# Sixteen-bit limits, the place of two maxima and the output store in a quantised feed forward

**Trace summary.** The page is one execution under the profiler, slowest core; times in us unless marked ns, Lnnn a source line. Parts: engine busy times, 40 slices in busy tenths (PEclk is TensorE's granted clock), DMA queues, the critical chain, the costliest instruction groups (busy, mean ns, idle before and its releaser), DMA issues.

```text
span 3123.3 us, 45859 instructions
## 1 busy us (share of the span) xinstructions
PE 2588.6 (83%) x18381; PEld 1885.0 (60%) x18381; DVE 1775.8 (57%) x4202; ACT 1043.0 (33%) x2389; POOL 516.3 (17%) x532
## 2 busy tenths in 40 slices
PE   6899898899999788886459959999965898987783
PEld 3666556544488687563348857888733777744542
DVE  5555433476401686648611136766567777769656
ACT  2333310132210233223311115555441566524344
POOL 3222200000121100002020023223201333311000
PEclk8999898899999777987669979999976999988686
DMA  3100000222210231000086721111002112100000
GB/s 120 27 24 25 28 6 1 93 68 71 73 59 21 90 108 62 1 2 1 22 310 250 259 81 54 47 47 54 29 0 103 54 62 62 47 31 3 3 0 14
DMA packets 46964, 188.15 MB, mean 60 GB/s; under 512 B 6400, under 2 KB 20512, under 8 KB 42144
## 3 DMA queue, kind: packets, MB, share of 16 engines
q1 hardware_dynamic: 45216, 181.03, 17.0%
q0 software_dynamic: 1536, 4.20, 0.4%
HBM read 174.94 MB, written 9.18 MB: 59 GB/s over the span
## 4 chain that ended last, share of the span: by engine, by line
PE 67%; DVE 18%; ACT 7%; issue 5%; POOL 2%; DMA 1%; DVEq 0%; SPq 0%; POOLq 0%; ACTq 0%
PE bank L521 54%; PE bank L2962 2%; PE bank L531 1%; ACT weights L2991 1%; PE bank L661 1%; PE bank L979 1%; PE bank L2043 1%; PE bank L1297 1%; PE bank L4019 1%; DVE stats L598 1%; ACT L_xattn_scratch L1028 1%; DVE L_xattn_parts L3348 1%; PE bank L3281 1%; DVE L_xattn_scratch L1986 1%; DVE L_attn_scratch L2521 1%
## 5 line engine op out<-in xcount | busy, mean ns | idle before, releaser
L521 PE MATMUL bank<-L_xattn_parts 128*128 128x258 f32 (+1 forms) x2304 | 415.7, 335 | 29.0 <-DVE L_xattn_parts L3348 12.8
L521 PEld LDWEIGHTS bank<-L_xattn_parts 128*128 128x128 f32 x2304 | 344.8, 194 | 84.1 <-issue 43.5
L3089 POOL TENSOR_SCALAR weights<-weights,L_xattn_scratch 128x257 f32<-128x257 f32 x256 | 234.5, 935 | 485.6 <-DVE L_xattn_scratch L3032 485.6
L521 PE MATMUL bank<-L_ffn_scratch,weights 128*128 128x512 f32 (+2 forms) x548 | 233.3, 585 | 0.0
L521 PE MATMUL bank<-L_ffn_scratch 128*128 128x128 f32 (+4 forms) x1396 | 211.2, 305 | 11.3 <-DVE L_ffn_scratch L3612 10.7
L521 PEld LDWEIGHTS bank<-L_ffn_scratch 128*128 128x128 f32 (+3 forms) x1396 | 176.8, 184 | 39.2 <-issue 17.3
L2991 ACT ACTIVATE weights<-bank,L_xattn_scratch 128x257 f32<-128x257 f32 x256 | 118.5, 474 | 202.6 <-DVE L_xattn_scratch L3027 202.5
L521 PE MATMUL bank<-weights,L_xattn_scratch 128*128 128x512 f32 (+2 forms) x420 | 173.2, 559 | 13.9 <-DVE L_xattn_scratch L1180 10.7
L521 PEld LDWEIGHTS bank<-L_ffn_scratch,weights 128*128 128x128 f32 (+1 forms) x548 | 103.9, 199 | 128.9 <-issue 128.6
L521 PE MATMUL bank<-L_xattn_scratch 128*128 128x64 f32 (+3 forms) x928 | 160.6, 329 | 24.9 <-ACT L_xattn_scratch L1034 16.6
L521 PE MATMUL bank<-L_ffn_more_parts,L_ffn_parts 128*128 128x512 f32 x768 | 176.5, 392 | 0.0
(11 more groups left out here) (505 smaller groups left out, 4844.1 us busy)
## 6 DMA issues: line engine op xcount, KB each, us to landing
L_ffn_scratch<-in_s_Wgu SPq DMA_DIRECT2D x23, 2144.0 KB, 8.8
L_xattn_scratch<-in_ctx SPq DMA_DIRECT2D x54, 579.0 KB, 3.8
weights<-in_s_eW SPq DMA_DIRECT2D x32, 512.0 KB, 3.8
L_xattn_scratch<-in_ctx_twice SPq DMA_DIRECT2D x22, 579.0 KB, 3.7
XN<-in_s_eW SPq DMA_DIRECT2D x32, 256.0 KB, 2.8
L_xattn_scratch<-in_ctx SPq DMA_DIRECT2D x32, 193.0 KB, 2.4
weights<-in_ctx_twice SPq DMA_DIRECT2D x10, 579.0 KB, 3.7
weights<-in_ctx SPq DMA_DIRECT2D x10, 579.0 KB, 3.8
```

Source lines behind the costliest of these rows:

```text
L521: done = pe.e.matmul(out, lhsT=l, rhs=r, start=first and i == 0, stop=stop and i == n - 1)
L3089: g.e.tensor_scalar(p, p, total, None, ALU.mult).then_inc(*g.did("weights_divided"))
```

**Timings so far.**

| | before |
|---|---|
| median of 3 runs | 3122.63 us (3120.43 to 3124.44) |
| profiled execution: time; span | 3124.58 us; 3123.3 us |
| TensorE matmul busy, whole span | 2588.6 us (83%) |
| VectorE busy | 1775.8 us (57%) |
| ScalarE busy | 1043.0 us (33%) |
| granted TensorE clock, mean | 0.877 |
| 3020 to 3040 us: TensorE, VectorE, ScalarE busy | 20.00, 13.01, 14.95 us |
| 3040 to 3060 us: the same | 0.97, 19.61, 11.46 us |
| 3060 to 3080 us: the same | 1.91, 17.24, 17.87 us |

**Computes.**

```python
def act_qdq(x):
    qmax = 2.0 ** (ACT_BITS - 1) - 1.0          # ACT_BITS = 16
    scale = jnp.maximum(jnp.max(jnp.abs(x)) / qmax, 1e-12)
    return jnp.clip(jnp.round(x / scale), -qmax - 1.0, qmax) * scale

def fixed_qdq_u16(x):
    scale = 1.0 / 65536.0
    return jnp.clip(jnp.round(x / scale), 0.0, 65535.0) * scale
...
x = act_qdq(x)
up = act_qdq(x @ lpbq_dequant(w_up).T)
gate = act_qdq(x @ lpbq_dequant(w_gate).T)
sig = fixed_qdq_u16(jax.nn.sigmoid(gate))
gate = act_qdq(gate * sig)
o = act_qdq(gate * up)
return o @ lpbq_dequant(w_down).T
...
x = x + _L3_ffn_ref(_layernorm(x, axis=-1), L3_ffn_w_gate, L3_ffn_w_up, L3_ffn_w_down)
```

**Modification.** The limits of the 16-bit roundings are left out, so that each rounding is one VectorE pass where it was two (three where a limit stood on each side); the limits of the sigmoid stay. The largest token value is taken from the normalised tokens ahead of their transpose. The gate's largest value is spread before the first up projection. ScalarE copies the chunks of up, and VectorE takes their largest values, by the list `UP_STEPS`; the scale of up is made one step ahead of the last gate step. A one-column Sigmoid stands ahead of the copies of gate. ScalarE's order of the conversions of up and gate differs. The result is stored in two transfers of four token tiles each, each after its own adds.

```diff
--- before.py
+++ after.py
@@ -3952,7 +3952,12 @@
 L3F_BANKS = 7
 
 
+
+UP_STEPS = (0, 1), (1, 2), (2, 4), (4, 5), (5, 6), (6, 6)
+
+
 def l3_ffn(c):
+
 
     m = l3_ffn_memory(c)
     l3_ffn_pe(c, m)
@@ -3972,7 +3977,8 @@
     m.scale = [(c.tmp(1), c.tmp(1)) for _ in range(5)]
     m.unit, m.both = c.tmp(1), c.tmp(1)
     m.up, m.gate = (c.tmp(L3F_HC * NT).rearrange("p (f n) -> p f n", f=L3F_HC) for _ in range(2))
-    m.x_parts, m.parts = c.tmp(4), [c.tmp(L3F_HC) for _ in range(4)]
+    m.x_parts, m.parts = c.tmp(2), [c.tmp(L3F_HC) for _ in range(4)]
+    m.table = c.tmp(1)
     m.sig = [c.tmp(NT) for _ in range(3)]
     m.bank = lambda n: n % L3F_BANKS
     return m
@@ -3995,7 +4001,7 @@
         for n in ns:
             o, h = divmod(n, 2)
             b = m.bank(2 * L3F_HC * call + n)
-            pe.wait_ge(at("x_rounded", 3 * h + 2), free.get(b))
+            pe.wait_ge(at("x_rounded", 2 * h + 1), free.get(b))
             mm(pe, B[b], [(w[:, k, o * P:(o + 1) * P], c.XT[:, k, h * HALF:(h + 1) * HALF]) for k in range(DC)]
                ).then_inc(*pe.did("projected"))
             free[b] = at("act_projected", 2 * L3F_HC * call + n)
@@ -4006,11 +4012,8 @@
     largest_pe(c, m.largest[0], 3, 0)
     pe.wait_ge(at("weights_flipped", len(m.flips) - 1))
     project(m.turned["gate"], 0, range(2 * L3F_HC))
-    project(m.turned["up"], 1, range(2))
-    largest_turn_pe(c, m.largest[1], L3F_BANKS, 1)
-    project(m.turned["up"], 1, range(2, 3))
-    largest_spread_pe(c, m.largest[1], L3F_BANKS, 1)
-    project(m.turned["up"], 1, range(3, 2 * L3F_HC))
+    largest_pe(c, m.largest[1], L3F_BANKS, 1)
+    project(m.turned["up"], 1, range(2 * L3F_HC))
     for i in (2, 3, 4):
         largest_pe(c, m.largest[i], L3F_BANKS, i)
     for f in range(L3F_HC):
@@ -4053,22 +4056,32 @@
     flips(range(4))
     turn_act(c, c.XT)
     flips(range(4, len(m.flips)))
+    a.e.activation(m.table, c.const("ones")[:, 0:1], ACT.Sigmoid).then_inc(*a.did("act_step"))
     for n in range(2 * L3F_HC):
         copies(m.gate, 0, n)
     a.wait_ge(a.last())
-    for f in range(L3F_HC):
-        copies(m.up, 1, 2 * f)
-        shift(m.gate[:, f], 1, None)
-        copies(m.up, 1, 2 * f + 1)
+    for f, (f0, f1) in enumerate(UP_STEPS):
+        if f0 == f1:
+            shift(m.gate[:, f], 1, None)
+        for i in range(f0, f1):
+            copies(m.up, 1, 2 * i)
+            if i == f0:
+                shift(m.gate[:, f], 1, None)
+            copies(m.up, 1, 2 * i + 1)
         if f:
             sigmoid(f - 1)
+    a.wait_ge(a.last())
+    for f in range(2):
+        shift(m.up[:, f], 2, None)
     sigmoid(L3F_HC - 1)
-    for f in range(L3F_HC):
+    for f in range(2, L3F_HC):
         shift(m.up[:, f], 2, None)
     for f in range(L3F_HC):
-        shift(m.gate[:, f], 3, None)
-        a.wait_ge(at("up_rounded", f))
+        a.wait_ge(at("shifted", L3F_HC + f))
         a.e.activation(m.up[:, f], m.up[:, f], ACT.Copy, bias=-ROUND).then_inc(*a.did("up_whole"))
+        if f:
+            shift(m.gate[:, f - 1], 3, None)
+    shift(m.gate[:, L3F_HC - 1], 3, None)
     for f in range(L3F_HC):
         shift(m.gate[:, f], 4, None)
 
@@ -4094,34 +4107,26 @@
             done = v.e.tensor_tensor(inv, inv, units, ALU.mult)
         done.then_inc(*v.did("scales"))
 
-    for n in range(4):
-        h, k = divmod(n, DC)
-        v.wait_ge(at("features", n))
-        absmax(v, m.x_parts[:, n:n + 1], c.XT[:, k, h * HALF:(h + 1) * HALF]).then_inc(*v.did("dve_step"))
+    v.wait_ge(c.normals[TILES - 1])
+    for h in range(2):
+        absmax(v, m.x_parts[:, h:h + 1], c.xn_flat[:, h * NT:(h + 1) * NT]).then_inc(*v.did("dve_step"))
     scale(m.x_parts, 0)
     sc, inv = m.scale[0]
     v.wait_ge(v.last())
     for h in range(2):
         x = c.XT[:, :, h * HALF:(h + 1) * HALF]
+        v.wait_ge(at("features", 2 * h + 1))
         v.e.tensor_scalar(x, x, inv, ROUND, ALU.mult, ALU.add).then_inc(*v.did("x_rounded"))
         v.wait_ge(v.last())
-        v.e.tensor_scalar(x, x, ROUND, L3F_QMAX, ALU.subtract, ALU.min).then_inc(*v.did("x_rounded"))
-        v.wait_ge(v.last())
-        v.e.tensor_scalar(x, x, -L3F_QMAX - 1.0, sc, ALU.max, ALU.mult).then_inc(*v.did("x_rounded"))
+        v.e.tensor_scalar(x, x, ROUND, sc, ALU.subtract, ALU.mult).then_inc(*v.did("x_rounded"))
 
     def largest_of(y, call, f):
         v.wait_ge(at("act_projected", 2 * (HC * call + f) + 1))
         absmax(v, m.parts[call][:, f:f + 1], y[:, f]).then_inc(*v.did("dve_step"))
 
-    def clip(x, n, signal):
-
-        v.wait_ge(at("shifted", n))
-        v.e.tensor_scalar(x, x, ROUND + L3F_QMAX, ROUND - L3F_QMAX - 1.0, ALU.min, ALU.max).then_inc(*v.did(signal))
-
     def round_gate(f):
         x = m.gate[:, f]
-        clip(x, f, "dve_step")
-        v.wait_ge(v.last())
+        v.wait_ge(at("shifted", f))
         v.e.tensor_scalar(x, x, ROUND, m.unit, ALU.subtract, ALU.mult).then_inc(*v.did("gate_rounded"))
 
     def gate(f):
@@ -4139,24 +4144,23 @@
     scale(m.parts[0], 1)
     v.wait_ge(v.last())
     v.e.tensor_scalar(m.unit, m.scale[1][0], 1.0 / L3F_UNIT, None, ALU.mult).then_inc(*v.did("dve_step"))
-    for f in range(HC):
+    v.wait_ge(v.last())
+    for f, steps in enumerate(UP_STEPS):
         round_gate(f)
         if f:
             gate(f - 1)
-        largest_of(m.up, 1, f)
-    scale(m.parts[1], 2)
+        for i in range(*steps):
+            largest_of(m.up, 1, i)
+        if steps[1] == HC and steps[0] < HC:
+            scale(m.parts[1], 2)
     gate(HC - 1)
     scale(m.parts[2], 3)
     v.wait_ge(v.last())
     v.e.tensor_tensor(m.both, m.scale[2][0], m.scale[3][0], ALU.mult).then_inc(*v.did("dve_step"))
     for f in range(HC):
-        clip(m.up[:, f], HC + f, "up_rounded")
-    for f in range(HC):
         x = m.gate[:, f]
-        v.wait_ge(at("shifted", 2 * HC + f))
-        v.e.tensor_scalar(x, x, ROUND, L3F_QMAX, ALU.subtract, ALU.min).then_inc(*v.did("dve_step"))
-        v.wait_ge(v.last(), at("up_whole", f))
-        v.e.scalar_tensor_tensor(out=x, in0=x, scalar=-L3F_QMAX - 1.0, in1=m.up[:, f], op0=ALU.max, op1=ALU.mult
+        v.wait_ge(at("shifted", 2 * HC + f), at("up_whole", f))
+        v.e.scalar_tensor_tensor(out=x, in0=x, scalar=ROUND, in1=m.up[:, f], op0=ALU.subtract, op1=ALU.mult
                                  ).then_inc(*v.did("dve_step"))
         v.wait_ge(v.last())
         absmax(v, m.parts[3][:, f:f + 1], x).then_inc(*v.did("dve_step"))
@@ -4165,9 +4169,7 @@
     for f in range(HC):
         x = m.gate[:, f]
         v.wait_ge(at("shifted", 3 * HC + f))
-        v.e.tensor_scalar(x, x, ROUND, L3F_QMAX, ALU.subtract, ALU.min).then_inc(*v.did("dve_step"))
-        v.wait_ge(v.last())
-        v.e.tensor_scalar(x, x, -L3F_QMAX - 1.0, sc, ALU.max, ALU.mult).then_inc(*v.did("rounded"))
+        v.e.tensor_scalar(x, x, ROUND, sc, ALU.subtract, ALU.mult).then_inc(*v.did("rounded"))
     for t in range(TILES):
         v.wait_ge(at("output", t))
         v.e.tensor_tensor(c.X[:, t, :], B[t][:, :D], c.X[:, t, :], ALU.add).then_inc(*v.did("added"))
@@ -4192,10 +4194,13 @@
         for i, (name, body) in enumerate(todo):
             c.begin(name, todo[i + 1][0] if i + 1 < len(todo) else None)
             body(c)
+        stored = c.named("x_stored")
+        for n in range(2):
+            tiles = slice(n * TILES // 2, (n + 1) * TILES // 2)
+            sp.wait_ge(c.at("added", tiles.stop - 1))
+            sp.e.dma_start(out[:, tiles], c.X[:, tiles]).then_inc(*sp.did("x_stored", 16))
         sp.wait_ge(*c.ends())
-        stored = c.named("x_stored")
-        sp.e.dma_start(out, c.X).then_inc(*sp.did("x_stored", 16))
-        sp.e.wait_ge(stored.sem, 16)
+        sp.e.wait_ge(stored.sem, 32)
 
 
 def kernel(**inputs):
```

**Outcome.** The kernel needs nearly the same time, 0.33% less.

| | before | changed |
|---|---|---|
| median | 3122.3 us (7 runs, 3120.19 to 3124.76) | 3114.51 us (7 runs, 3100.33 to 3117.27) |
| ratio to before, 95% interval | | 0.9967 [0.9951, 0.9982] |
| profiled execution | 3124.58 us | 3100.33 us, 14 us under its median |
| last block, first weight transpose to end of span | 3123.3 - 2984.41 = 138.9 us | 3099.0 - 2967.41 = 131.6 us |

The kernel got 7.8 us faster by the medians. The profiled execution of the changed kernel is 24 us shorter than that of before, and most of that lies ahead of the change: the last block starts 17 us earlier, behind instructions that are the same, in the same order on every engine. So the block is read by itself, from its first weight transpose on. There the gain is 7.3 us.

What follows compares the result with a forecast made beforehand. The last block was taken to run nearly in series, VectorE setting the pace between gate and down projection, ScalarE second. Gains of 1.7 + 6 + 0.7 + 1.2 = 9.6 us gave 3113 us, range 3109 to 3117 us.

Steps and rivals of the forecast that it cites:

- Tokens taken sooner gain nothing: Token scale: taking the maximum sooner gains nothing, as TensorE's weight transposes still come before the scale is turned.
- 0.7 us from the tokens' limit: Ahead of the first projection: one limit fewer gives 0.7 us, the price of such a pass.
- Gate loop, third scale 1.6 to 2 us earlier: Gate loop: with the tokens' 0.7 us counted in, the third scale comes 1.6 to 2 us earlier.
- the gate's earlier scale: Gate loop: spreading the gate's maximum ahead of the up projections gains 1 us, not 2.
- six limits of 0.64 us: Gate loop: six limit passes of 0.64 us each leave the loop, 3.8 us.
- new waiting: Gate loop: about 3 us return, as VectorE waits while one step copies two chunks of up ahead of the second sigmoid.
- the strongest way to lose: TensorE, idle 3 us, drops its clock; all twelve up halves take twice 1.84 us, ending near 3126 us; slower 0.02.
- Product loop, 6 us: Product loop: limits on up and on the product go, 7.8 us, of which ScalarE's exposed conversions take back 2.
- Down projection 0.7 us: Ahead of the down projection: one limit fewer gives 0.7 us.
- store 1.2 us: Final store: with half of the 1 MB under way during the last adds, 1.2 us less.

**Why the prediction came out, and which step missed.**

**The main cause.** The forecast was 3113 us (3109 to 3117), and the median is 3114.51 us. The last block, counted from its first weight transpose, took 138.9 us before; two profiled executions of the changed kernel took 131.6 us (TensorE's clock fell in a stop) and 129.1 us (it did not). The missing limits made most of it: with the limits alone left out of the kernel before, the block took 130.2 us, 8.7 us less. In that block VectorE and ScalarE work in series between scales, so VectorE passes that go shorten the time until a wait for ScalarE takes their place: 13.3 us of passes went for these 8.7 us. Of the rest, the store in two transfers saves 1.5 us (from last add to the end 2.7 us instead of 4.2 us). The new order on ScalarE and VectorE with the early table load saves 2.0 us up to the last add: that is the difference between the limits alone (126.05 us from the block's start) and the changed kernel with TensorE's old order (124.07 us), and 1.5 us of it lies between the third scale (that of gate times sigmoid) and the largest product. The new place of the gate's maximum on TensorE, ahead of the projection of up, costs 2.3 us in the execution where the clock held (129.1 against 126.8 us with the old order) and 4.8 us where it fell (131.6 us). Each of these block times is one execution.

**Tokens taken sooner gain nothing: held.** TensorE still has its weight transposes to do. In the changed kernel VectorE waited 3.67 us for the turned maxima instead of 1.40 us, and read them 8.4 us after the block's start in both.

**0.7 us from the tokens' limit: held.** From the first rounding pass on the tokens to the gate projection it took 1.7 us instead of 2.4 us in all five profiles of kernels without the limits. It does not always show in the block's times: the gate projection started 11.3 to 11.4 us after the block's start in two of them, against 12.1 us before, but at 12.2 us in the other three, where the token transposes ran at a granted clock of 0.6 instead of over 0.8 (3.1 to 3.2 us instead of 2.2 to 2.3 us).

**Gate loop, third scale 1.6 to 2 us earlier: this is the step that missed.** Its terms were 1 us from the gate's earlier scale, six limits of 0.64 us and the 0.7 us of the tokens, less about 3 us of new waiting for up. They add up to 2.5 us and not to 1.6 to 2, and the six passes had taken 0.68 us each. Where the clock fell, the third scale came 2.2 us later than before (85.2 against 83.0 us from the block's start); where it held, 1.3 us earlier (81.7 us).

Two terms were mis-sized. The first is the gate's earlier scale. TensorE now stops while it waits for the gate's maxima, and ScalarE's first copy of up, which stands ahead of the first gate rounding, waits with it. From the maxima to the first rounding pass on gate it took 5.5 us before, 5.0 us where the clock held and 7.0 us where it fell: a gain of 0.5 us or a loss of 1.5 us, not 1 us gained. The second is the new waiting, 3.9 us where the clock held: of the six limits' 4.1 us only 0.2 us were left from the first rounding to the third scale (40.1 us instead of 40.3 us). VectorE waited 1.87 us ahead of the second sigmoid, as was foreseen, and also 1.42 us ahead of the second gate chunk and 0.59 us ahead of the last sigmoid.

Where the clock fell, TensorE had been idle for 2.14 us; the granted clock went to 0.5 (1.2 GHz) and the first copy of up came 5.2 us after the maxima. In the other execution it stayed at 1.0 through the same stop, and the copy came after 3.2 us. The prediction had this fall only as the strongest way to lose, with all twelve halves of up at the lower clock and an end near 3126 us that it does not work out. It struck the first two halves, by 2.0 and 1.2 us, and cost 3.2 us up to the third scale. The Trainium skill, "TensorE: Matmul & The Clock Gate", section "HAM oscillation — how this bites in real kernels", describes waits for a DMA between groups of matmuls that send the array back to half rate; the execution that fell agrees, though its wait was for VectorE (0.50 in the window after the stop), and the other shows that it need not happen in each execution.

With TensorE's old order the stop does not exist: three halves of up are projected while the maximum is found. There the clock stayed at 1.0, the second gate chunk waited for nothing, the second sigmoid for 0.16 us, the third scale came at 79.1 us and the block took 126.8 us. The gate's scale came 4.2 us after the maxima there and under 2 us after them in the new order with the clock held. So what the new order of TensorE was to bring, an earlier scale, is worth less than up being ready.

**Product loop, 6 us: held.** From the third scale to the largest product it took 16.1 us instead of 22.5 us in both executions, 6.4 us less. ScalarE's conversions became the wait, as the forecast had it, and took back 1.4 us of 7.8 (2 us were forecast). The chain of waits of the changed kernel, from the scale of up to the first product (start us, us, what):

```profile
3043.99 1.14 ACT L_ffn_scratch L4047
3045.13 0.96 ACT L_ffn_scratch L4052
3046.11 1.06 ACT L_ffn_scratch L4054
3047.16 4.16 ACT L_ffn_scratch L4047 x4
3051.32 1.89 ACT L_ffn_scratch L4081 x2
3053.21 1.05 ACT L_ffn_scratch L4047
3054.28 1.24 DVE L_ffn_scratch L4163
```

All pieces up to the product are ScalarE's, with the last sigmoid (L4052, L4054) among the conversions. The scale of up, made a step earlier, pays only in part because ScalarE then works through this queue for 11 us.

**Down projection 0.7 us, store 1.2 us: held.** They measured 0.7 us and 1.5 us.

**The sum, and luck.** 9.6 us were forecast. In the execution whose clock held the block gained 9.8 us: the gate loop fell 0.4 us short of its 1.7, and the product loop and the store made it up with 0.4 and 0.3 us more than forecast. Where the clock fell it gained 7.3 us, 0.9 us of it because the down projection met a better clock (19.6 us to the first add at a granted 0.92, instead of 20.5 us at 0.87). The medians differ by 7.8 us. That the median came within 1.5 us of the forecast is in part luck: the part ahead of the block took 9 us more in one execution of the changed kernel than in the other.

**What stays open.** All five profiles of kernels without the limits reach the last block 7 to 17 us before the kernel before does, though the instructions ahead of it are the same; their mean granted clock is 0.881 to 0.886 against 0.877. Beside the kernel before at 3122.65 us, the limits alone were 13.1 us faster by the medians, while the block accounts for 8.7 us. Why the part ahead of the block ran faster in these runs was not settled, and no part of it is put down to the change. Nor is it known why the clock fell in one execution of the changed kernel and not in the other, or how often it does. With two matmuls put into the stop the clock held too, and the block took 128.9 us, but as it also held once without them, that shows no gain.

**What to carry to other kernels.**

In a stretch where two engines hand tensors to each other between scales of a whole tensor, count passes: each elementwise pass of VectorE that went was worth its full time here (0.73 us a step) until the other engine's queue became the wait, and over the block 8.7 of 13.3 us. Before moving a small reduction ahead of a batch of matmuls, check what TensorE does while it waits; an idle stop of 2.1 us delayed the whole batch here and in one of two executions brought the lower clock, and keeping three halves of the projection ahead of the reduction was worth 2.3 to 4.8 us. Where a stage at the end is to be judged in a kernel whose earlier part varies by more than the change is worth (9 us here between two executions), read that stage from its own first instruction.

**What the runs showed of the hardware.**

The changed kernel fell to 1.2 GHz in a stop of TensorE of 2.14 us in one execution (granted clock 0.50 in the window after it) and stayed at 2.4 GHz through the same stop in another; the fall cost 3.2 us up to the next scales, and the blocks differ by 2.5 us of about 130. A sigmoid table load of 1283 ns stood on the chain where the first sigmoid asked for it; a one-column Sigmoid issued earlier moved it into ScalarE's idle time. In the changed kernel with TensorE's old order the first sigmoid product started 46.8 us after the block's start, against 48.0 us with the limits alone left out, where the load stood on the chain. The Trainium skill, "ScalarE: Activation LUTs", section "What ACT_TABLE_LOAD costs", states about 1283 ns for the load, and the trace agrees to the nanosecond.
